# Between the layers of a four-layer gated cross-attention: loads moved, the first key split shared with VectorE, one block for normalisation and queries

**Trace summary.** How to read it: one execution, slowest core, us unless ns; L and a number is a source line. 1 busy time by engine, 2 the same in 40 slices (tenths; PEclk the granted TensorE clock), 3 DMA queues, 4 the chain that set the end, 5 groups by cost and what they waited for, 6 DMA issues and landing times. The chain is left out here.

```text
span 2313.6 us, 42051 instructions
## 1 busy us (share of the span) xinstructions
PE 1944.4 (84%) x15713; PEld 1368.9 (59%) x15713; DVE 1594.6 (69%) x3002; ACT 1226.5 (53%) x2071; POOL 946.5 (41%) x922
## 2 busy tenths in 40 slices
PE   3489999999999977599999965399999995966668
PEld 3356556565565644488877852178887773544435
DVE  3487887777777764688887878578888875543355
ACT  0266656565565632377777742177777772212222
POOL 0166665756666642376767633044333300000000
PEclk7699999999999987799999986699999997987879
DMA  1300000000000004555555303474534300014500
GB/s 48 80 13 14 14 15 25 14 14 26 14 14 1 1 33 110 50 134 137 138 133 131 97 27 92 81 115 119 124 101 123 99 2 1 0 47 116 140 1 7
DMA packets 82883, 141.66 MB, mean 61 GB/s; under 512 B 25488, under 2 KB 63464, under 8 KB 77964
## 3 DMA queue, kind: packets, MB, share of 16 engines
q1 hardware_dynamic: 78992, 122.53, 22.6%
q10 hardware_dynamic: 3708, 16.67, 2.7%
HBM read 111.43 MB, written 27.75 MB: 60 GB/s over the span
## 5 line engine op out<-in xcount | busy, mean ns | idle before, releaser
L902 DVE CUSTOM_DVE_ANT_0 attn_prob<-attn_score,heads_bias 100x1444 f32<-100x1444 f32 x256 | 425.4, 1662 | 142.1 <-PE attn_score L750 138.0
L847 ACT ACTIVATE attn_prob<-attn_prob,attn_nmax 100x1444 f32<-100x1444 f32 x256 | 383.8, 1499 | 87.9 <-DVE attn_nmax L902 78.4
L1122 POOL TENSOR_TENSOR attn_acc<-attn_acc,attn_z 121x400 f32<-121x400 f32 (+2 forms) x352 | 366.5, 1041 | 71.1 <-ACT attn_z L1283 23.9
L1276 ACT ACTIVATE attn_z<-attn_score,attn_bias 121x400 f32<-121x400 f32 (+2 forms) x416 | 246.5, 593 | 251.9 <-PE attn_score L1159 248.8
L760 PEld LDWEIGHTS attn_ring<-k_ident,attn_prob 100*121 100x121 f32 (+1 forms) x3072 | 364.7, 186 | 24.2 <-issue 1.3
L1159 PE MATMUL attn_score<-attn_Q,attn_kT 128*121 128x400 f32 (+2 forms) x832 | 354.1, 509 | 21.1 <-DVE attn_rm L1338 17.8
L760 PE MATMUL attn_ring<-k_ident,attn_prob 100*121 100x100 f32 (+1 forms) x3072 | 363.1, 268 | 0.0
L1342 DVE SCALAR_TENSOR_TENSOR attn_rm<-attn_score,attn_bias,attn_rm 121x400 f32<-121x400 f32 (+2 forms) x384 | 242.6, 632 | 163.1 <-ACT attn_z L1276 158.6
L1170 PE MATMUL attn_av<-attn_z,attn_V 121*128 121x400 f32 (+2 forms) x832 | 354.9, 511 | 0.0
L708 POOL TENSOR_TENSOR attn_pT<-attn_pT,heads_GT 121x400 f32<-121x400 f32 x192 | 197.3, 1042 | 116.4 <-ACT attn_pT L840 115.8
L1159 PEld LDWEIGHTS attn_score<-attn_Q,attn_kT 128*121 128x121 f32 (+2 forms) x832 | 151.5, 185 | 152.2 <-issue 62.4
(11 more groups left out here) (441 smaller groups left out, 2733.3 us busy)
## 6 DMA issues: line engine op xcount, KB each, us to landing
heads_stack<-k SPq DMA_DIRECT2D x192, 270.8 KB
k<-heads_kparts SPq DMA_DIRECT2D x16, 1083.0 KB, 4.4
heads_ctxT<-ctxT ACTq DMA_DIRECT2D x12, 722.0 KB, 5.9
attn_kT<-ctxT SPq DMA_DIRECT2D x10, 722.0 KB, 8.9
attn_V<-in_ctx SPq DMA_DIRECT2D x10, 665.5 KB
ctxT<-attn_ctxT SPq DMA_DIRECT2D x8, 722.0 KB, 3.3
attn_ctx<-in_ctx SPq DMA_DIRECT2D x8, 665.5 KB
heads_Q<-q SPq DMA_DIRECT2D x16, 225.0 KB
```

Source lines behind the costliest of these rows:

```text
L847: nc.scalar.activation(p, p, ACT.Exp, bias=nmax[:, n % 2, h:h + 1], scale=-1.0, accum_out=den[:, n % 2, h:h + 1]).then_inc(prob_ready, 1)
L902: v.tensor_tensor_reduce(prob[:, s % NP, :], s_ps[0:T, 0:S2], bias[n % 2][:], 1.0, FLT_MAX, ALU.add, ALU.min, nmax[:, n % 2, h:h + 1]).the ...
L1122: nc.gpsimd.tensor_tensor(a[0:kc, :], a[0:kc, :], zz[0:kc, c, :], ALU.add).then_inc(summed, 1)
L1276: nc.scalar.activation(z[k % 3][0:kc, c, :], s_ps[i % R0][0:kc, 0:GT4], ACT.Identity, bias=MB[0:kc, c, n:n + 1]).then_inc(z_copied, 1)
```

**Old kernel.**

| | before |
|---|---|
| time, median of 3 | 2323.78 us |
| profiled execution, its time / its span | 2315.28 us / 2313.6 us |
| PE busy | 1944.4 us (84%) |
| DVE (VectorE) busy | 1594.6 us (69%) |
| ACT (ScalarE) busy | 1226.5 us (53%) |
| POOL (GpSimd) busy | 946.5 us (41%) |

**Computes.**

```python
x = x + tanh(g_xattn[0]) * L0_xattn(ctx, layernorm(x), mask, ...)        # 16 heads, keys ctx and x
x = x + tanh(g_ffn[0])   * L0_ffn(layernorm(x), ...)                     # 8 experts of 64, squared relu, top 2
x = x + tanh(g_xattn[1]) * L1_xattn(layernorm(x), ctx, ctx, group, mask, ...)
x = x + tanh(g_ffn[1])   * L1_ffn(layernorm(x), ...)                     # inputs and weights rounded to fp4, width 352
x = x + tanh(g_xattn[2]) * L2_xattn(layernorm(x), ctx, ctx, ..., attn_mask, ...)
x = x + tanh(g_ffn[2])   * L2_ffn(layernorm(x), ...)                     # 32 experts of 64 and a shared one, top 8
x = x + tanh(g_xattn[3]) * L3_xattn(ctx, ctx, layernorm(x), ...)
x = x + tanh(g_ffn[3])   * L3_ffn(layernorm(x), ...)

def L1_xattn(query, key_in, value, group_prob, mask):                    # 16 heads of 8 features
    q, k, v = heads(query @ wq + bq), heads(key_in @ wk + bk), heads(value @ wv + bv)
    logits = q @ k.T / sqrt(8) + (1 - mask) * -1e9
    attn = softmax(logits) * group_prob
    return merge(attn @ v) @ wo + bo
# L2_xattn: the same with q @ k.T / sqrt(8) + attn_mask, padding as -inf, and no group_prob
```

**Patch.** Seven edits in one: (1) the separate blocks that issued the feed-forward loads are gone, and SyncE issues these loads inside the attention block, at its third batch; (2) of the twelve operations that split the first keys, VectorE does eight in the block before the feed-forward batches and four at the start of that block, GpSimd none; (3) in layer 0's routing block ScalarE clears the banks and empties the first key product ahead of the softmax's exponential; (4) normalisation and queries are one block, in which batch 0 goes all the way first, then batches 1 to 4, then 5 to 7; (5) `derive` is cut into stages that run in layer 0's last batch, a stage per chunk from chunk 9 of each of its four groups; (6) with it the turn of layer 2's weights moves from after the last group to the first group of the last batch; (7) in `derive` the order of the small operations changes.

```diff
 normalise:  (vector)
                 nc.vector.memset(mv[:, 0, 0:1], 0.0).then_inc(xn_ready, 1)
+                if project:
+                    project.open_split(dve, range(8))
 route:  (scalar)
+                if project:
+                    project.open_act(act, range(1))
                 ...
                     nc.scalar.activation(r1[:], r1[:], ACT.Exp).then_inc(act_done, 1)
                 if project:
-                    project.open_act(act)
+                    project.open_act(act, range(1, len(project.open_jobs)))
 route:  (vector, kind 0, after the gates)
+                    if project:
+                        project.open_split(dve, range(8))
 ffn:  (vector)
                 v.memset(sg[0][:, 0:1], 0.0).then_inc(ready, 1)
+                if opening:
+                    opening.open_split(dve, range(8, 12))
                 products(0, 0, 0)
 Heads:
+    def open_split(self, dve, ops):
+        for done in ops:
+            self.split_op(dve, self.nc.vector, 0, done, lambda u: (self.open_out, u + 1))
     def open_pool(self, pool):
-        for done in range(self.NSPLIT):
-            self.split_op(pool, self.nc.gpsimd, 0, done, lambda u: (self.open_out, u + 1))
         self.build_bias(pool, 0)
 Heads.queries:  (vector; ranges = [(0, 1), (1, 5), (5, 8)])
+                moments(0, 1)
+                moments(1, B)
+                dve.wait_ge(rstd_ready, 1)
+                apply(0)
+                parts(0)
+                dve.wait_ge(rstd_ready, 2)
+                for b in range(1, B):
+                    apply(b)
+                parts(1)
+                parts(2)
 Heads.run:  (sync)
+                        if n == 2:
+                            feed.load(sp)
                         self.load_q(sp, n + 1)
 attention0:
-        if k == NG:
-            at(k, 9, "W")
+        if n == B - 1 and j == 0:
+            at(k, 6, "W")
 attention0:  (vector)
-                        if k == NG and c == NCH0 - 1:
-                            W1.derive(dve)
-                        if k == NG + 1 and c == 4:
-                            dve.wait_ge(act_out, ring.emptied(0, "W", "a"))
-                            W2.derive(dve)
+                        if n == B - 1 and k < NG and c >= 9:
+                            if (j, c) == (2, 9):
+                                dve.wait_ge(act_out, ring.emptied(0, "W", "a"))
+                            (W1 if j < 2 else W2).derive(dve, 4 * (j % 2) + c - 9)
 flamingo:  (for layers 1 and 2)
-                begin_loads(nc, [feed])
-                attend(nc, K, heads)
+                attend(nc, K, heads, feed)
 attend:
-        normalise(nc, K, f"ln{kind}a", XN, XT)
-        heads.queries(XT, n_)
-    heads.run()
+        heads.queries(n_)
+    heads.run(feed)
```

More of the change, by code:

```diff
@@ L242, in _ @@
                 if project:
-                    project.open_act(act)
+                    project.open_act(act, range(len(project.open_jobs)))
                 for n in range(2):
@@ L514, in open_pe, with open_act @@
             i_.then_inc(self.open_full, 1)
-    def open_act(self, act):
+    def open_act(self, act, jobs):
         nc = self.nc
-        for t in self.open_ps:
-            nc.scalar.copy(t[96:P, 384:BANK], self.K["ident"][96:P, 0:P]).then_inc(self.open_cleared, 1)
-        for m, name in enumerate(self.open_jobs):
+        if jobs[0] == 0:
+            for t in self.open_ps:
+                nc.scalar.copy(t[96:P, 384:BANK], self.K["ident"][96:P, 0:P]).then_inc(self.open_cleared, 1)
+        for m in jobs:
+            name = self.open_jobs[m]
             what, k, ps = name[0], int(name[1]), self.open_ps[m % 4]
@@ L555, in open_stacks, with queries @@
         self.load_mask(sp, 1)
[L557 to L564, removed]
+    def queries(self, s):
+        nc, X, ident, scale = self.nc, self.K["X"], self.K["ident"], -float(D // NH) ** -0.5
+        XN, XT, q, qp = s.sb("XN", [T, B, D]), s.sb("XT", [P, B * T]), s.sb("q", [P, B * T]), self.qp
+        st, mv, rs = s.sb("stats", [T, B, 6]), s.sb("meanvar", [T, B, 2]), s.sb("rstd", [T, B])
+        ranges = [(0, 1), (1, 5), (5, 8)]
+        xt_ps, q_ps = s.banks("xt", 3), s.banks("q", 3)
+        stats_done, var_ready, rs_order, rstd_ready = (s.sem("stats_done"), s.sem("var_ready"), s.sem("rs_order"),
+                                                       s.sem("rstd_ready"))
+        xn_ready, xt_full, xt_done, full, order = (s.sem("xn_ready"), s.sem("xt_full"), s.sem("xt_done"), s.sem("q_full"),
+                                                   s.sem("dve_order"))
         with nc.Block() as block:
@@ L568, in _ @@
             def _(pe):
-                for n in range(2):
-                    nc.tensor.matmul(ps[n][:, 0:4 * T], self.W["q"], XT[:, n * 4 * T:(n + 1) * 4 * T], start=True,
-                                     stop=True).then_inc(full, 1)
+                for r, (lo, hi) in enumerate(ranges):
+                    pe.wait_ge(xn_ready, hi)
+                    for b in range(lo, hi):
+                        i_ = nc.tensor.transpose(xt_ps[r][:, (b - lo) * T:(b - lo + 1) * T], XN[:, b, :], ident[0:T, 0:T])
+                    i_.then_inc(xt_full, 1)
+                    pe.wait_ge(xt_done, r + 1)
+                    nc.tensor.matmul(q_ps[r][:, 0:(hi - lo) * T], self.W["q"], XT[:, lo * T:hi * T], start=True,
+                                     stop=True).then_inc(full, 1)
+            @block.scalar
+            def _(act):
+                for r, (lo, hi) in enumerate(ranges):
+                    act.wait_ge(xt_full, r + 1)
+                    nc.scalar.copy(XT[:, lo * T:hi * T], xt_ps[r][:, 0:(hi - lo) * T]).then_inc(xt_done, 1)
+            @block.gpsimd
+            def _(pool):
+                for n, (lo, hi) in enumerate(((0, 1), (1, B))):
+                    pool.wait_ge(var_ready, hi)
+                    nc.gpsimd.tensor_scalar(rs[:, lo:hi], mv[:, lo:hi, 1], EPS, None, ALU.add).then_inc(rs_order, 1)
+                    pool.wait_ge(rs_order, n + 1)
+                    nc.gpsimd.tensor_tensor(rs[:, lo:hi], rs[:, lo:hi], self.K["mhalf"][0:T, lo:hi],
+                                            ALU.pow).then_inc(rstd_ready, 1)
             @block.vector
@@ L575, in _, with moments, apply, parts @@
                 v, link = nc.vector, Link(dve, order)
[L576 to L581, removed]
+                def moments(lo, hi):
+                    for b in range(lo, hi):
+                        v.bn_stats(st[:, b, :], X[:, b, :]).then_inc(stats_done, 1)
+                    dve.wait_ge(stats_done, hi)
+                    for b in range(lo, hi):
+                        v.bn_aggr(mv[:, b, :], st[:, b, :]).then_inc(var_ready, 1)
+                def apply(b):
+                    v.tensor_scalar(XN[:, b, :], X[:, b, :], mv[:, b, 0:1], rs[:, b:b + 1], ALU.subtract,
+                                    ALU.mult).then_inc(xn_ready, 1)
+                def parts(r):
+                    lo, hi = ranges[r]
+                    dve.wait_ge(full, r + 1)
+                    x = q[:, lo * T:hi * T]
+                    p0, p1, p2 = (qp[:, m, lo * T:hi * T] for m in range(3))
+                    link(v.tensor_scalar(x, q_ps[r][:, 0:(hi - lo) * T], self.W["bq"], scale, ALU.add, ALU.mult))
                     link(v.tensor_copy(p0, x))
@@ L605, in store_q, with run @@
                 sp.dma_start(to, self.qp[:, a, T:B * T].rearrange("p (b t) -> p b t", t=T)).then_inc(self.q_stored, 16)
-    def run(self):
+    def run(self, feed):
         nc, K, kind, W, ins, ctxT_dram = self.nc, self.K, self.kind, self.W, self.ins, self.ctxT_dram
@@ L1601, in turn, with derive @@
         return i_
-    def derive(self, dve):
+    def derive(self, dve, stage):
         v, w, by = self.nc.vector, self.w, self.by
-        if not self.turned:
+        if stage == 0 and not self.turned:
             dve.wait_ge(self.loaded, 16 * len(self.loads))
-        for a, b in ((self.wkd[:], w[:, 1, :]), (by[:, 1, :], self.row[:, 1, :]), (self.wqd[:], w[:, 0, :]),
-                     (by[:, 0, :], self.row[:, 0, :])):
+        if stage < 4:
+            a, b = ((self.wkd[:], w[:, 1, :]), (by[:, 1, :], self.row[:, 1, :]), (self.wqd[:], w[:, 0, :]),
+                    (by[:, 0, :], self.row[:, 0, :]))[stage]
             for j in range(4):
@@ L1611, in derive @@
                               b.rearrange("p (g j d) -> p j g d", j=4, g=4)[:, j]).then_inc(self.order, 1)
[L1612 to L1619, removed]
+        if stage == 4:
+            dve.wait_ge(self.order, 16)
+            for m in range(2):
+                v.tensor_tensor(by[:, m, :], by[:, m, :], self.K["ident"][:], ALU.mult).then_inc(self.order, 1)
+            for j in range(4):
+                v.tensor_scalar(self.o[:, j, :], w[:, 3, :], self.K["jm"][:, j:j + 1], None, ALU.mult).then_inc(self.order, 1)
+        if stage == 5:
+            dve.wait_ge(self.order, 18)
+            for m, column in enumerate((self.bq, self.bk)):
```

(14 more changed lines are left out.)

**After the run.** The edit saved 1.1% of the run time.

The kernel after takes 2296.34 us, the median of 5 runs (2291.89 to 2305.35); the kernel before took 2323.78 us (2318.06 to 2327.69 in 5 runs of the same comparison). The ratio is 0.9889, with a 95% interval of 0.9862 to 0.9916. The profiled execution of after took 2296.34 us, its span 2294.6 us.

A forecast was written before the change was run, and what follows sets the result against it. Between the layers the chain of blocks, with no engine full, was taken to set the time. Savings of 16.9 + 5.4 + 3.2 + 3 + 2.5 + 0.5 = 31.5 us gave 2292 us, range 2284 to 2303.

The forecast's parts named there:

- The load blocks: Two load blocks between layers: VectorE's waits of 3.90 and 14.35 us, against 0.68 at an ordinary block end, give 16.9 us.
- slack inside the attention: Inside the attention, the moved loads sit beside traffic with tens of microseconds of slack.
- The strongest way to a slower time: Layer 2's early loads make PE wait some 25 us, derive delays four groups 3 us more each: near 2329 us; slower 0.03.
- One block for normalisation and queries: Ahead of attention: one block end less, batch 0's parts fill the wait; 17.3 us becomes 14.6, 5.4 us over two layers.
- Routing in layer 0: PE stood 3.37 us before the key products because ScalarE cleared banks late; about 3.2 us goes, VectorE's split hides behind PE.
- Layer 0's feed-forward part: First feed-forward batches: GpSimd stretches VectorE's work; it keeps bias and values, so only part returns, an estimated 3 us.
- Layer 1's feed-forward part: About 4.5 us returns, the normalisation block is held about 2 us longer: 2.5 us net.
- The two-microsecond cost: Layer 1: the eight split operations hold the normalisation block about 2 us longer.
- The return: Layer 1's feed-forward part: about 4.5 us comes back, before the longer normalisation block is taken off.
- derive: Layer 0's attention: about 4.5 us of PE's end wait goes, two groups' maxima slip 2 us each: 0.5 us net.
- The opening claim: Between the layers no engine is full; the chain of blocks sets the time, so what leaves it comes off one for one.

**Why the prediction was right.**

The forecast was 2292 us from a sum of 31.5 us of waits and stretches between the layers; the kernel takes 2296.34 us against 2323.78, and its ratio of 0.9889 (0.9862 to 0.9916) stands for 20 to 32 us. The main cause of the gain is that two blocks went away in which every engine waited while SyncE issued the next feed-forward loads: alone that shortened the stretches around them by 17.65 us, over half of the whole.

- **The load blocks.** Forecast: VectorE's waits of 3.90 and 14.35 us, less an ordinary block end of 0.68 us, 16.9 us. With only the loads moved into the attention the two stretches shrank by 3.61 and 14.04 us, 17.65 us together, and the kernel took 2308.87 us against 2323.37 (ratio 0.992, 0.9891 to 0.9949). The forecast's reason, slack inside the attention, holds: SyncE now issues the loads in the third batch (16 us of it in layer 2, 3.2 us in layer 1), where before it stood still for 14.9 and 30.8 us until the parts of the next keys were ready. The key stacks come 2.4 us later in layer 2, and the batches behind keep their length (338.28 us against 338.20). The strongest way to a slower time, that late key stacks would make TensorE wait, did not come.
- **One block for normalisation and queries.** Forecast 2.7 us in each layer. Alone it shortened the stretch by 2.20 and 2.15 us, and the kernel took 2318.05 us. A little less than forecast: in after the block takes 15.1 us, not the 14.6 us that were estimated, and VectorE still waits 2.54 us in it for batches 1 to 4 to come back from TensorE.
- **Routing in layer 0.** Forecast 3.2 us for the earlier clearing of the banks; 5.0 us came. TensorE went from the routing's multiplications into the key products without its idle 3.37 us, and the granted clock rose earlier (0.63 instead of 0.50 during the key products), so the key products took 4.22 us instead of 5.15 and the value products 2.78 instead of 3.40. The wait was sized right; the clock was missing. All three traces with the earlier clearing show it (key products 4.06 to 4.53 us), none of the three without it (5.15 us each).
- **Layer 0's feed-forward part.** Forecast 3 us for GpSimd no longer slowing VectorE. With the split moved the part took 42.35, 42.38 and 44.48 us in three traces; without it, 45.48, 45.55 and 46.81 us. The means differ by 2.9 us, and each group spreads by over 1 us. The size came out, the mechanism only in part. In the first batch nothing is gained for certain (13.2 to 14.4 us against 13.5 to 13.6): the four split operations there run beside GpSimd's bias and values. In the second and third batch VectorE's work fell by only 0.8 us (4.87 to 4.08), while TensorE's same 39 multiplications took 6.4 to 7.9 us instead of 10.2 to 10.3, at a granted clock of 0.83 to 1.00 instead of 0.58 to 0.64. Whether the edit brings the earlier clock is not shown, so this term came out right partly by luck.
- **Layer 1's feed-forward part.** Forecast 2.5 us net; 0.7 us came, in all three traces with this edit. The two-microsecond cost was right (the normalisation block went from 17.94 to 20.26 us). The return was mis-sized: 4.5 us forecast, 3.0 us measured. The rows of after show which step failed, the part of the wait that was to return; VectorE's split operations stand first, then GpSimd's operations of the same time:

```profile
1396.82 0.41 DVE L444 CAST heads_kparts<-heads_k 128x482 bf16<-128x482 f32 x1
1397.26 0.66 DVE L446 TENSOR_TENSOR heads_kparts<-heads_k,heads_kparts 128x482 bf16<-128x482 f32 x1
...
1399.53 2.91 DVE L444 CAST heads_kparts<-heads_k 128x480 bf16<-128x480 f32 x1
1402.48 4.78 DVE L446 TENSOR_TENSOR heads_k<-heads_k,heads_kparts 128x480 f32<-128x480 f32 x1
1407.29 1.35 DVE L444 CAST heads_kparts<-heads_k 128x480 bf16<-128x480 f32 x1
1408.68 1.60 DVE L446 TENSOR_TENSOR heads_kparts<-heads_k,heads_kparts 128x480 bf16<-128x480 f32 x1
```

```profile
1398.31 3.87 POOL L468 TENSOR_SCALAR heads_bias<-heads_pad 100x1444 f32<-100x1444 uint8 x1 [15.77 <-POOLq L182]
1402.27 3.25 POOL L470 TENSOR_TENSOR heads_bias<-heads_bias,heads_attn 100x1444 f32<-100x1444 f32 x1
1405.48 4.28 POOL L548 TENSOR_TENSOR heads_V<-heads_V,L2a_bv 121x512 f32<-121x512 f32 x3
```

  The four operations left at the start of the feed-forward block take 10.7 us beside GpSimd, which has moved up to the same moment, instead of some 2.1 us without it (0.41 and 0.66 us each in the block before); the first products start only behind them. The contention was not removed but moved onto other operations of the same chain. The Trainium skill, "SBUF — State Buffer", section "Who interferes with whom", says that VectorE's copies and casts in the two-port modes, and its operations with two SBUF inputs against a GpSimd operation that reads SBUF, share a port pair with GpSimd, and that whichever issues second is blocked until the first is done. The trace agrees that it blocks: the operation of 4.78 us, 0.66 us in the block before, started 0.21 us behind a GpSimd operation of 3.25 us. It ended 1.7 us after that operation, beside GpSimd's next ones, so here the wait was longer than for the first alone.
- **derive.** Forecast: 4.5 us gained at the end, about 4 us lost in the last batch's groups, 0.5 us net. In the trace 5.66 us were gained in the step that held the wait, 3.59 us were lost in the last batch's groups and 1.89 us in the last step, where TensorE now waits 2.96 us for GpSimd's sums: the wait for VectorE had hidden that one. With derive back in its old place the kernel took 2291.88 us (ratio 0.985, interval overlapping with that of after), so no gain from the move is shown.

Taken alone, the parts shorten their stretches by 17.65 + 4.35 + 5.0 + 2.9 + 0.7 + 0.2 = 30.8 us, against the 31.5 us of the sum. That the two agree so well is partly luck: routing gave 1.8 us more than forecast and layer 1's feed-forward part 1.8 us less. In the profiled execution of after these stretches, without derive, are 32.1 us shorter, and from the last addition of layer 0's attention to layer 2's feed-forward part 27.1 us of it were left: layer 1's first batch took 84.98 us instead of 80.04, because TensorE stayed at half clock (0.50) in the second 15 us of the attention, where it had 0.99 before. The forecast had no term for this. That loss goes with no one edit: with derive moved back and the same code from there on, layer 1's first batch took 79.42 us and layer 2's 83.87 us. In six traces the first batch took 78 to 80 us in seven cases and 82 to 85 us in five. The two profiled spans differ by only 19.0 us, because the code ahead of these parts and behind them, which the change leaves alone, took 4.4 and 3.8 us longer in the execution of after; over the six traces these two stretches spread by 4.6 and 5.5 us.

The opening claim, that what leaves the chain between the layers comes off one for one, fits the mean times within the scatter of the runs. The 20 runs of before beside the single edits have a mean of 2323.1 us. With the loads alone the mean is 16.7 us less for 17.65 us of stretch, with the one block alone 5.4 us less for 4.35 us, with the split and the earlier clearing alone 8.4 us less for 8.05 us, and with everything but derive's move 32.2 us less. The whole change has 25.3 us less (5 runs against 5), below the 30.8 us of its parts; nothing here tells whether the late clock or chance made that difference.

Left open: the two kernels with both stretches ahead of the attentions at their old length or longer (before, and the split alone) had four short first batches of four, those with a shorter stretch three of eight. Whether a shorter stretch makes the late rise of the clock likelier is not shown.

**What to carry to other kernels.**

A block that only issues loads costs every engine the issuing engine's whole time, so read it as the wait at the block's end, and put such loads where the issuing engine has slack. When work is taken from one engine to end contention, look at what moves up into its place: here the next operations of GpSimd met VectorE's new ones, and of the 4.5 us forecast 3.0 came back, against 2.3 us of new work. When a wait goes, look at what ends next behind it: TensorE's wait for derive gave way to one for GpSimd. And stretches taken apart at the same operations in each trace resolve tenths of a microsecond where the clock is the same, while the times of whole runs spread by 10 us.

**What the runs showed of the hardware.**

TensorE's granted clock rose at very different moments behind the same code. In the 15 us ahead of each of the twelve attentions of layers 1 and 2 in the six traces, in which TensorE was busy for 4.6 to 5.7 us, it was 0.50 to 0.61, and in the first 15 us of the attention 0.50 to 0.54. In the second 15 us it was 0.97 to 1.00 in seven cases, 0.73 and 0.74 in two, and still 0.50 in three, although TensorE was then busy for 15.00 of 15.00 us. The first batch was short in just those seven cases, and such a draw is worth 3 to 6 us. The Trainium skill, "TensorE: Matmul & The Clock Gate", section "What's actually happening", says that the throttled state is the default, that activity releases it, and that the moment varies from run to run for the same kernel. That it varies agrees with these traces (79.42 and 84.98 us for one batch); the half microsecond that the section gives for the variation does not, since the same code was at 1.00 through one such second stretch and at 0.50 through another.

Single loads held SyncE for long: the last of layer 2's eight feed-forward loads, the shared expert's down weights, took 5.11 us to issue before the change and 4.81 us in the attention; the first of the eight took 0.32 us in both places.
